# Graph-attention layers on eight cores: the first W_qk pair issued by ScalarE instead of SyncE

### What does this kernel compute?

```python
def _L0_gnn_ref(x, mask, adjacency_mat, distance_mat, W_qkv, W_out, b_out):
    qkv = (x @ W_qkv).reshape(B, N, HEADS, 3, DIM_HEAD)        # N = 512, D = 256, 8 heads of 64
    q, k, v = (jnp.transpose(qkv[..., i, :], (0, 2, 1, 3)) for i in range(3))
    dots = jnp.einsum('bhid,bhjd->bhij', q, k) * scale
    m2 = mask[:, None, :, None] & mask[:, None, None, :]
    dots = jnp.where(m2, dots, -big)
    attn = jax.nn.softmax(dots, axis=-1) * LA
    ...                                                        # + LG * adj + LD * exp(-dist)
    out = jnp.einsum('bhij,bhjd->bhid', attn, v)
    ...
    return out @ W_out + b_out
...
x = _layernorm(x + _L0_gnn_ref(x, nodemask, adj, adj, ...), axis=-1)
x = _layernorm(x + _L1_gnn_ref(x, adj, ...), axis=-1)          # GAT-like weights, 3 hops
```

### What was edited?

SyncE no longer issues W_qk pair 0 as its third transfer; the mask row moves up to that place, and pairs 1 to 3 and all that follows move up by one. ScalarE issues pair 0 on its own queue, ahead of everything else in its program. The transfer, its destination and its semaphore are the same.

```diff
@@ -621,8 +621,9 @@
             sp.sem_inc(out_stored.sem, 16)
             load_x_turned(0)
             for i in range(HT):
-                sp.dma_start(raw_weights[i], w_qk[i].rearrange("p (t n) -> p t n", t=KT)).then_inc(qkv_loaded[i], 16)
-                if i == 0:
+                if i > 0:
+                    sp.dma_start(raw_weights[i], w_qk[i].rearrange("p (t n) -> p t n", t=KT)).then_inc(qkv_loaded[i], 16)
+                else:
                     sp.dma_start(mask_row_u8[:, :], nodemask.rearrange("(a b) n -> a (b n)", a=1)).then_inc(mask_loaded, 16)
             load_adj(0)
             sp.dma_start(raw_v, w_v.rearrange("p (t n) -> p t n", t=KT)).then_inc(qkv_loaded[HT], 16)
@@ -944,6 +945,7 @@
 
         @block.scalar
         def _(act):
+            act.dma_start(raw_weights[0], w_qk[0].rearrange("p (t n) -> p t n", t=KT)).then_inc(qkv_loaded[0], 16)
 
             def weights_high(i):
 
```

### Where does the old version spend its time?

One profiled execution on the slowest core, in us unless ns is written; L12 is line 12 of the kernel. 1 busy time (PEld: TensorE's weight loads), 2 busy tenths in 40 slices (PEclk: granted clock), 3 DMA queues, 4 the chain that ended last, 5 costly groups with the idle time before them and its releaser, 6 DMA issues.

```text
span 196.1 us, 4003 instructions; the slowest of 8 cores (194.0 to 196.1 us)
## 1 busy us (share of the span) xinstructions
PE 184.2 (94%) x1322; PEld 149.0 (76%) x1322; DVE 161.8 (83%) x523; ACT 134.2 (68%) x294; POOL 92.4 (47%) x108
## 2 busy tenths in 40 slices
PE   7679999999999999999999999999999999999850
PEld 7567787767768668688878696766878999979850
DVE  1257899989999999697999999998682879996873
ACT  4379996987989989664668885997951232484533
POOL 1028948675665235720615253779900110367164
PEclk9999999999999999999999999999999999999997
DMA  5896973000000000000000300000000000000023
GB/s 129 230 356 184 289 212 105 3 0 0 3 2 0 0 0 3 0 5 2 2 0 0 110 0 5 0 0 3 0 0 3 2 0 0 3 2 0 3 81 133
DMA packets 8422, 9.17 MB, mean 47 GB/s; under 512 B 1361, under 2 KB 7122, under 8 KB 8402
## 3 DMA queue, kind: packets, MB, share of 16 engines
q1 hardware_dynamic: 8402, 8.92, 15.0%
HBM read 7.87 MB, written 1.05 MB: 45 GB/s over the span
## 4 chain that ended last, share of the span: by engine, by line
PE 76%; issue 8%; DVE 5%; DMA 4%; ACT 3%; POOL 3%; SPq 0%; POOLq 0%; ACTq 0%
PE turned_bank L886 16%; PE out_bank L909 14%; PE job_bank L876 13%; PE job_bank L665 9%; PE job_bank L667 9%; PE job_bank L666 9%; DMA adjacent<-in_W_qk_dram 4%; PE job_bank L736 2%; PE job_bank L738 1%; PE job_bank L737 1%; POOL rstd L1376 1%; PE turned_bank L909 1%; DVE hop L1307 1%; POOL edge L547 1%; ACT mask_in L1029 1%
## 5 line engine op out<-in xcount | busy, mean ns | idle before, releaser
L1396 POOL TENSOR_TENSOR probs<-probs,row_inv 128x512 f32<-128x512 f32 x32 | 33.9, 1062 | 34.9 <-DVE row_inv L1176 34.8
L1167 DVE CUSTOM_DVE_ANT_0 probs<-job_bank,column_bias,row_neg_scale 128x512 f32<-128x512 f32 x64 | 46.8, 747 | 2.9 <-issue 2.9
L1102 ACT ACTIVATE probs<-probs,exp_bias 128x512 f32<-128x512 f32 x64 | 45.6, 714 | 1.8 <-DVE exp_bias L1167 1.7
L1185 DVE TENSOR_TENSOR turned<-turned_bank,edge_sent 128x512 f32<-128x512 f32 x64 | 41.2, 682 | 2.8 <-PE turned_bank L886 1.3
L886 PE MATMUL turned_bank<-ident,probs 128*128 128x128 f32 x256 | 34.1, 276 | 0.0
L886 PEld LDWEIGHTS turned_bank<-ident,probs 128*128 128x128 f32 x256 | 28.5, 141 | 7.3 <-issue 5.5
L1110 ACT ACTIVATE probs<-probs,row_inv 128x512 f32<-128x512 f32 x32 | 23.0, 718 | 6.8 <-DVE row_inv L1176 6.5
L909 PE MATMUL out_bank<-turned,value 128*64 128x256 f32 x192 | 22.7, 384 | 0.0
L1376 POOL TENSOR_TENSOR rstd<-var,neg_half 128x1 f32<-128x1 f32 (+1 forms) x12 | 7.8, 651 | 23.2 <-DVE var L1195 23.2
L909 PEld LDWEIGHTS out_bank<-turned,value 128*64 128x64 f32 x192 | 13.0, 137 | 7.2 <-issue 1.5
L547 POOL TENSOR_TENSOR edge<-edge,adjacent 128x512 f32<-128x512 f32 x8 | 10.4, 1294 | 15.4 <-ACT edge L1057 15.4
(11 more groups left out here) (210 smaller groups left out, 484.1 us busy)
## 6 DMA issues: line engine op xcount, KB each, us to landing
adjacent<-in_adj_t_dram SPq DMA_DIRECT2D x4, 512.0 KB, 9.5
x_turned<-in_x_t_dram SPq DMA_DIRECT2D x4, 256.0 KB, 6.2
adjacent<-in_W_qk_dram SPq DMA_DIRECT2D x4, 256.0 KB, 7.2
mix<-in_x_dram SPq DMA_DIRECT2D x2, 512.0 KB, 5.0
edge<-in_W_v_dram SPq DMA_DIRECT2D x1, 512.0 KB, 9.8
hop<-in_L_gnn_W_out_dram SPq DMA_DIRECT2D x1, 512.0 KB, 11.4
out_dram<-y SPq DMA_DIRECT2D x1, 512.0 KB, 3.0
out_dram<-adjacent SPq DMA_DIRECT2D x4, 128.0 KB, 1.9
```

Source lines behind the costliest of these rows:

```text
L1102: nc.scalar.activation(half, half, ACT.Exp, bias=exp_bias[:, u % STATS:u % STATS + 1], scale=-1.0, accum_out=row_sum[:, i:i + 1]).then_inc ...
L1167: nc.vector.tensor_tensor_reduce(out=unit_probs(s, u), in0=bank[plan.bank["score", u]][:, :], in1=column_bias[:, :], scale=row_neg_scale[: ...
L1185: nc.vector.tensor_tensor(turned[:, u % 2, :, i * P:(i + 1) * P], turned_bank[u % 2][:, :].rearrange("p (j i) -> p j i", j=NT), receivers( ...
L1396: nc.gpsimd.tensor_tensor(half, half, row_inv[:, i:i + 1].broadcast_to([P, N]), ALU.mult).then_inc(probs_written[u % NT].sem, 1)
```

### How fast was the old version?

| what | value |
|---|---|
| median of 3 runs | 197.75 us (197.0 to 198.48) |
| profiled execution's own time | 197.84 us |
| its span (slowest core, core 1) | 196.1 us; the eight cores 194.0 to 196.1 us |
| TensorE busy | 184.2 us, 94% of the span |
| VectorE, ScalarE, GpSimd busy | 83%, 68%, 47% |
| granted TensorE clock per core | 0.988 to 0.994 |
| 256 KB W_qk pairs, issue to landing | median 7.2 us |
| 512 KB adjacency halves, issue to landing | median 9.5 us |

### What was expected?

The prediction took the wait for W_qk pair 0 to bound the start, with TensorE carrying the chain behind the scores. It summed 197.75 - 1.35 = 196.4 us, with 194.9 to 198.2 us in 8 of 10 cases.

### Faster or slower?

New time over old: 1.0051, so slower.

| | before | changed |
|---|---|---|
| median of 20 executions each | 196.96 us | 198.62 us |
| ratio of the times | | 1.0051, 95% interval 1.0028 to 1.0074 |
| profiled execution's own time | 197.84 us | 199.98 us |
| its slowest core (core 1 in both) | 196.1 us | 198.2 us |
| its eight cores | 194.0 to 196.1 us | 194.1 to 198.2 us |

The change made the kernel about 0.5% slower.

A forecast was written before the change was run, and what follows sets the result against it.

The forecast's parts named there:

- W_qk pair 0 bounds the start, and about 1.3 us of its wait comes back: Before the first scores: the kernel waits for this transfer; issuing it earlier gains 1.7 us at most, 1.3 to 1.4 counted.
- The pair would be there by 5 to 7 us: At kernel start: W_qk pair 0, issued at about 0.8 us on its own queue, lands by 5 to 7 us.
- the mask would then be the gate: On ScalarE: the mask cast, 6.00 to 7.06 us, precedes the pair, whose high part starts at about 7.1, not 8.98 us.
- Sharing the DMA engines with x costs some tenths: At kernel start: the pair shares the DMA engines with x, so x and mask may come some tenths of a us later.
- the strongest way to the other side: The pair delays x halves and mask by about 3 us, high part 1 us later: 198.8 us; no chance of its own.
- No later load swallows an earlier start: Behind the first scores: TensorE carries 76% of the span, DMA 4%, so no later load should cancel the gain.

The follow-up runs named there:

- the second trace: The changed kernel run and traced again as it is, beside other experiments on one chip: 198.79 us, ratio 1.0052 (1.0012 to 1.0093) to the kernel before.

### Why was the prediction wrong?

The main cause: the 256 KB of the pair, issued first, take DMA time from the two x halves, which ScalarE needs before anything else. On average over the eight cores the high part of x half 0 starts 1.5 us later (5.2 against 3.8 us), and on the worst core 2.4 us later than on the worst core before (6.50 against 4.06 us). ScalarE works in order, so the mask cast waits behind x (on average 6.9 against 5.9 us), TensorE idles behind its transposes, and on some cores the granted clock then falls to 1.2 GHz for the first products. The pair itself landed early, but its high part comes behind the mask cast and starts later on average than before (7.9 us, and 7.7 us in the second trace, against 7.4 us). Three runs show the cause of the late x: with the pair issued behind x half 0, x was back at 3.4 to 4.2 us (the pair then came last, and the kernel took 203.18 us); with an extra 256 KB beside x in the kernel before and SyncE's list as it was, x came at 4.2 to 6.8 us and the kernel took 201.37 us, 2.0% more; with the pair ahead of x on SyncE's own queue, x was late as well, the mask cast started at 7.0 us on average, and the ratio was 1.0045 (0.9995 to 1.0094). So it is the bytes ahead of x; that a second queue adds a small part is not excluded.

How much each part costs is estimated from the slowest core of each execution that the ratios use and whose cores are on record. In 24 of the changed kernel 13 have one of 195.2 to 195.9 us, 11 one of 196.5 us or more; in 29 of the kernel before only 3 reach 196.5 us, and the median of the rest is 195.2 us. The median of the 13 is 195.5 us and of the 11 is 197.1 us. On 10 of the 11 the slowest core has a mean granted clock of 0.983 to 0.986, on none of the 13 is it under 0.987. By this estimate late x alone adds about 0.3 us, and the fall of the clock 1.6 us more where it happens: 0.3 + 1.6 x (11/24 - 3/29) = 0.9 us, near the measured 1.0 us (0.51% of 197 us). The sum divides up the loss; it is no second proof, as it comes from the same executions. Over all executions in which no core takes 200 us, 16 of 29 reach 196.5 us against 10 of 36 before, and the same sum gives 0.7 us: the kernel before loses such time as well, only less often. Where an execution without a trace lost it is not on record; in the two traces of the changed kernel it was ahead of the first scores. In the second trace of the changed kernel two cores that start their mask products at 8.72 and 8.96 us start their scores at 14.05 and 15.77 us, and only the second has its clock at half. With 40 instead of 32 transposes ahead in the changed kernel, x was as late, no core's clock fell in the trace, and the ratio to the kernel before went from 1.005 to 1.0016 (0.998 to 1.0052); in 1 of its 10 timed executions the slowest core is over 196.5 us. That the clock has the larger part is thus likely, but not shown beyond the noise.

Point by point:

- *W_qk pair 0 bounds the start, and about 1.3 us of its wait comes back.* This held on one core of eight. The wait of 1.92 us was read on the core that ended last. Of the eight cores before, ScalarE waits for the pair on three (1.92, 1.14 and 0.59 us), and only on the first of them does TensorE then wait for its high part; on the other seven TensorE is held by the 32 transposes, which end at 6.4 to 7.9 us, or by the mask. Core 4 of the kernel before shows it, with the pair taken up at 6.20 us:

```profile
1.42 6.48 PE L673 MATMUL turned_bank<-ident 128*128 128x128 f32 x32 [1.42 <-POOL ident L1366]
...
6.20 0.61 ACT L951 ACTIVATE wqk_hi<-adjacent 128x512 fp32r<-128x512 f32 x1
7.83 0.39 PE L918 MATMUL out_bank<-mask_row,ones_row 1*128 1x512 bf16 x1
```

  With the pair not loaded at all the kernel was only 0.3% faster (196.56 against 197.23 us, ratio 0.9969, 0.994 to 0.9999). That is the ceiling of the whole idea, about half of what was forecast.
- *The pair would be there by 5 to 7 us.* Right, and rather better: it lands 3.0 to 5.5 us after its issue at 0.8 us, so at 3.8 to 6.3 us, and no core in two traces waits for it. That the mask would then be the gate was right too, but the cast did not stay at 6.00 us: on core 1 it starts at 8.93 us.
- *Sharing the DMA engines with x costs some tenths.* This step failed: x half 0 came 1.5 us later on average, the mask cast 1.0 us, which is more than the start could gain. The prediction had named it as the strongest way to the other side, with a delay of about 3 us and 198.8 us, and put that time outside its range. On core 1 x half 0 did come 2.7 us later (6.46 against 3.76 us) and the pair's high part 0.9 us later (9.88 against 8.98 us), much as described there. That the median of 198.62 us is so near 198.8 us is in part luck: on average the high part came only 0.5 us later, and the rest is the clock, which that way did not count. The Trainium skill, "DMA: Bandwidth & Descriptors", section "Issuing engines are not separate DMA queues", says that transfers issued from several engines run on the same 16 DMA engines and interleave, so that only issue time is saved. The traces agree on the interleaving: on core 1 the pair landed 2.7 us sooner (6.3 against 8.96 us), and x half 0 was taken up 2.7 us later.
- *The granted clock* was not in the sum. TensorE's idle time ahead of the mask products grew, and its clock fell on cores with late x. The Trainium skill, "TensorE: Matmul & The Clock Gate", Part 1, calls the throttled clock the default, which activity releases. The second trace of the changed kernel agrees: on one core the clock falls to 0.50 at 10 us, behind 1.36 us without work and the short mask products, and is back at 1.00 at 14 us, after TensorE has been busy from 9 us on. But another core idles 1.87 us and keeps 1.00.
- *No later load swallows an earlier start.* Right for the two kernels as traced: spans minus first scores are 181.2 to 182.1 us on all 24 cores of the three traces. It also means that nothing later makes up for a late start. It does not hold always: with the pair ahead of x on SyncE's own queue, one core waited 1.90 us for the adjacency and needed 185.2 us behind its first scores.

### What carries over to other kernels?

At the start of a kernel, when the DMA engines are busy (on one core of the changed kernel the profile puts their busy share at 0.87 to 1.26 between 3 and 6 us), putting one transfer first takes its time from another: ask which tile the in-order engines need first, and put no bytes ahead of it. The wait of the slowest core is one draw among eight; read the same wait on all cores before pricing it, and price a delay with what an idle TensorE may lose in clock. A run that leaves the transfer out altogether shows the ceiling: here it was 0.3%, against a forecast of 0.7%.

### What was not expected of the hardware?

- A transfer of 256 KB on an empty queue of its own took 3.0 to 5.5 us to land when it was issued first, and 5.7 to 8.3 us when issued at about 4 us, beside the transfers of another queue.
- In one execution of the changed kernel, with x issued at 0.86 or 0.87 us on every core, x half 0 is taken up at 4.10 us on one core and at 6.50 us on another.
- The idle time ahead of the mask products does not alone decide on the clock: it fell behind 1.36 us of idle time, with the mask products at 8.96 us, and held behind 1.87 us on another core, and behind 1.34 us with eight more transposes. What decides stays open.
